# Linear attention with a table-decoded FFN: prologue with four tiles open at once, later decode, nine pairs moved to ScalarE, last chunks in two steps

**Trace summary.** One profiled execution on the slowest core, in us unless ns is written; L12 is line 12 of the kernel. 1 busy time (PEld: TensorE's weight loads), 2 busy tenths in 40 slices (PEclk: granted clock), 3 DMA queues, 4 the chain that ended last, 5 costly groups with the idle time before them and its releaser, 6 DMA issues.

```text
span 2086.8 us, 30831 instructions; the slowest of 8 cores (2084.4 to 2086.8 us)
## 1 busy us (share of the span) xinstructions
PE 2052.5 (98%) x10049; PEld 952.4 (46%) x10049; DVE 1801.6 (86%) x2237; ACT 1864.1 (89%) x1166; POOL 172.4 (8%) x289
## 2 busy tenths in 40 slices
PE   5999999999999999999999999999999999999998
PEld 2444444444444444444444444444444444444443
DVE  4668888898999888998988898899898989989897
ACT  5799999899999899998899889999898989888896
POOL 1200000000000000001000000000001012111111
PEclk9999999999999999999999999999999999999999
DMA  9992143333444433449343454545444668778763
GB/s 222 197 197 76 67 122 122 102 119 113 131 132 122 116 103 116 132 133 188 97 138 132 144 170 142 162 151 153 161 151 153 161 207 227 221 197 227 209 186 111
DMA packets 150527, 313.49 MB, mean 150 GB/s; under 512 B 76386, under 2 KB 76514, under 8 KB 146146
## 3 DMA queue, kind: packets, MB, share of 16 engines
q1 hardware_dynamic: 110770, 176.25, 27.3%
q0 software_dynamic: 39600, 135.28, 26.3%
HBM read 253.82 MB, written 74.97 MB: 158 GB/s over the span
## 4 chain that ended last, share of the span: by engine, by line
PE 90%; DVEq 3%; DVE 2%; ACT 2%; DMA 1%; issue 1%; ACTq 0%; POOL 0%; POOLq 0%
PE kvb L1015 24%; PE pp L531 13%; PE pp L513 13%; PE kvb L1043 7%; PE ps_o L513 6%; PE ps_o L531 6%; PE pp L1015 5%; PE pp L996 3%; PE pp L1043 3%; PE kvb L1029 2%; DVEq L406 2%; PE ps_o L996 2%; PE ps_o L1043 1%; DMA wk_bf<-wk 1%; ACT pln L368 1%; PE kvb L567 1%
## 5 line engine op out<-in xcount | busy, mean ns | idle before, releaser
L368 ACT ACTIVATE pln<-gi,bi 128x2048 uint16<-128x2048 bf16 x870 | 1689.3, 1996 | 150.9 <-DVE wdec L407 150.4
L407 DVE TENSOR_TENSOR wdec<-wdec,pln 128x2048 uint16<-128x2048 uint16 x903 | 1106.2, 1225 | 118.4 <-ACT pln L368 39.1
L1015 PE MATMUL kvb<-xown,wring 128*128 128x512 bf16 x2304 | 506.7, 379 | 0.0
L1015 PEld LDWEIGHTS kvb<-xown,wring 128*128 128x128 bf16 x2304 | 223.7, 98 | 262.5
L531 PE MATMUL pp<-wv_bf,xmid 128*128 128x512 bf16 x1024 | 231.5, 379 | 0.0
L513 PE MATMUL pp<-wk_bf,xmid 128*128 128x512 bf16 x1024 | 231.3, 379 | 0.0
L1043 PE MATMUL kvb<-w3r,hT 128*128 128x512 bf16 x820 | 201.0, 379 | 0.0
L337 POOL DMA_DIRECT2D gi<-gidx x110 | 69.4, 631 | 1542.1 <-ACT pln L368 1142.5
L531 PEld LDWEIGHTS pp<-wv_bf,xmid 128*128 128x128 bf16 x1024 | 100.3, 98 | 120.7
L513 PEld LDWEIGHTS pp<-wk_bf,xmid 128*128 128x128 bf16 x1024 | 96.9, 98 | 105.8
L1043 PEld LDWEIGHTS kvb<-w3r,hT 128*128 128x128 bf16 x820 | 80.2, 98 | 96.7
(11 more groups left out here) (120 smaller groups left out, 1621.5 us busy)
## 6 DMA issues: line engine op xcount, KB each, us to landing
gi<-gidx POOLq DMA_DIRECT2D x110, 512.0 KB, 4.3
wring<-wh SPq DMA_DIRECT2D x86, 512.0 KB, 3.8
wh<-wdec POOLq DMA_DIRECT2D x67, 512.0 KB, 3.9
xt<-xb SPq DMA_DIRECT2D x32, 1024.0 KB, 7.8
wh<-wdec SPq DMA_DIRECT2D x60, 512.0 KB, 3.7
w3r<-wh SPq DMA_DIRECT2D x41, 512.0 KB, 8.5
gi<-gidx SPq DMA_DIRECT2D x19, 512.0 KB, 7.7
wk_bf<-wk POOLq DMA_DIRECT2D x16, 512.0 KB, 31.3
```

What stands on the lines that cost most here:

```text
L368: scalar.activation(out[:], gi[k % 2][:].bitcast(BF16), AF.Abs, bias=bi8[:, p : p + 1], scale=rsc[p]).then_inc(s_pl, 1)
L407: vector.tensor_tensor(wdec[k % 2][:], wdec[k % 2][:], pln[(7 * k + m) % NS][:], ALU.min).then_inc(s_mn, 1)
L1015: i = tensor.matmul(bank[g % 6][:], wring[k % 3][:, dc * 128 : (dc + 1) * 128], xown[:, dc, h2 * 512 : (h2 + 1) * 512], start=(dc == 0), s ...
```

**Timings so far.**

| | before |
|---|---|
| time, median of 3 | 2090.08 us (2088.53 to 2090.8) |
| profiled execution, its time | 2089.45 us |
| its span, slowest core (all cores) | 2086.8 us (2084.4 to 2086.8) |
| TensorE (PE) busy | 2052.5 us, 98% |
| VectorE (DVE) busy | 1801.6 us, 86% |
| ScalarE (ACT) busy | 1864.1 us, 89% |
| one decode plane on ScalarE (line 368) | 1996 ns, 870 of them |
| one minimum on VectorE (line 407) | 1225 ns, 903 of them |
| one pair on VectorE (lines 382 and 385) | 753 + 813 ns |
| granted TensorE clock in the slices | 9 tenths or more in all 40 |

**Reference program.**

```python
xn = layernorm(x)
Q = relu(xn @ Wq.T + bq) * decay        # 16 heads of 128
K = relu(xn @ Wk.T + bk) * decay
V = xn @ Wv.T + bv
KV = einsum('bhnd,bhne->bhde', K, V); Ksum = K.sum(axis=2)
attn = (Q @ KV) / (Q . Ksum + 1e-6) @ Wo.T + bo
ffn = (silu(xn @ lut[gate_idx].T) * (xn @ lut[up_idx].T)) @ lut[down_idx].T   # 5504 hidden, 16-entry table
y = x + attn + ffn
```

**Patch.**

- Prologue: x tiles 0 to 3 are loaded in halves, ahead of the weights; column block 0 of wk waits for tile 0. Tiles 0 to 3 have K (then V) open in four PSUM banks at once, and go through each quarter of the weight block as it comes. Tile 4 joins in between. K and V of units 0 to 7 get buffers of their own, kfirst and vfirst.
- VectorE normalizes the first half of tiles 0 to 3 and evicts all second halves of transposes.
- Decode: in the prologue nothing is decoded before tile 4 is through; the lists of the K and V stage and all later ones stand 5 planes lower. Tiles 96 to 128 have two VectorE pairs in every second tile, not in three of four: nine pairs become nine ScalarE planes (900 in all, not 891).
- Later weight blocks: block 1 waits for x tile 5, wk block 2 for the KV work of unit 7.
- End: in the last quarter the final eight chunks are done as four chunks over all row tiles, and then four for each row tile.

```diff
 def vec_pairs(k):
...
-    return 1 if k % 4 == 3 else 2
+    return 2 if k % 2 else 1
...
 def planes_by_unit():
-    out, n = [], PL_PRO
+    out, n = [], 2
     for u in range(NU):
-        if u >= 4:
-            n += 1 if u < 7 else (4 if u % 5 == 0 else 3)
+        if u >= 5:
+            n += 2 if u < 7 else (4 if u % 5 == 0 else 3)
...
-PL_PRO = 8
...
+        kfirst = sb(esS, "kfirst", [128, 8, 512], BF16)
+        vfirst = sb(esS, "vfirst", [128, NVF, 4, 129], BF16)
...
+        def ln_norm_lead(vector, t):
+            x_t, xn = xts[x_slot(t)], xns[xn_slot(t)]
+            if t >= 3:
+                vector.wait_ge(s_t, 2 * (t - 2))
+            vector.tensor_scalar(xn[:, 0:1024], x_t[:, 0:1024], mv[:, 0:1], rstd[:, t % 2 : t % 2 + 1],
+                                 ALU.subtract, ALU.mult).then_inc(s_n0, 1)
...
+        def k_first(tensor, u, c):
+            if c == 0:
+                if u == 4:
+                    tensor.wait_ge(s_sc8, 1)
+                elif u in (5, 6):
+                    tensor.wait_ge(s_ve, (1, 3)[u - 5])
+                elif u == 7:
+                    tensor.wait_ge(s_ke, 6)
+                tensor.wait_ge(s_xa, u + 1)
+            elif c == 2:
+                tensor.wait_ge(s_xb, u + 1)
+            if u == 0:
+                tensor.wait_ge(s_wk0[c], 16)
+            for dc in range(4 * c, 4 * c + 4):
+                i = tensor.matmul(k_bank(u)[:], xT(u, dc), wk_bf[:, 0, dc, :],
+                                  start=(dc == 0), stop=(dc == DC - 1))
+            if c == 3:
+                i.then_inc(s_k, 1)
...
+                for t in range(4):
+                    sync.dma_start(out=xts[t][:, 0:1024],
+                                   in_=xb[t * 128 : (t + 1) * 128, 0:1024]).then_inc(s_xl[t], 16)
+                    sync.dma_start(out=xts[t][:, 1024:2048],
+                                   in_=xb[t * 128 : (t + 1) * 128, 1024:2048]).then_inc(s_x[t], 16)
...
-                sync.wait_ge(s_wv0[2], 16)
...
+                sync.wait_ge(s_wv0[0], 16)
...
                 gpsimd.drain().then_inc(s_cst, 1)
+                gpsimd.wait_ge(s_x[0], 16)
                 for c in range(4):
...
                     if j == 1:
-                        gpsimd.wait_ge(s_x[0], 32)
-                    elif j == 3:
-                        gpsimd.wait_ge(s_xn, 2 * OT)
+                        gpsimd.wait_ge(s_x[1], 32)
+                    elif j == 2:
+                        gpsimd.wait_ge(s_kv, 8)
...
                 own_pe(tensor, 0)
-                tensor.wait_ge(s_sc8, 1)
-                for t in range(3):
-                    k_mm(tensor, t, t + 1)
-                k_mm(tensor, 3)
-                v_mm(tensor, 0)
-                v_mm(tensor, 1)
-                kv_mm(tensor, 0)
-                v_mm(tensor, 2)
-                kv_mm(tensor, 1)
-                v_mm(tensor, 3, 4)
-                kv_mm(tensor, 2)
-                for u in range(4, NU):
-                    k_mm(tensor, u, u + 1 if u < 7 else None)
+                k_first(tensor, 0, 0)
+                own_pe(tensor, 1)
+                k_first(tensor, 1, 0)
+                k_first(tensor, 0, 1)
+                k_first(tensor, 1, 1)
+                own_pe(tensor, 2)
+                for c in range(2):
+                    k_first(tensor, 2, c)
+                for u in range(3):
+                    k_first(tensor, u, 2)
+                own_pe(tensor, 3)
+                for u in range(3):
+                    k_first(tensor, u, 3)
+                for c in range(4):
+                    k_first(tensor, 3, c)
+                for u in range(4):
+                    v_first(tensor, u, 0)
+                for u in range(4):
+                    if u == 3:
+                        own_pe(tensor, 4)
+                    v_first(tensor, u, 1)
+                for c in range(4):
+                    k_first(tensor, 4, c)
+                for c in range(2):
+                    v_first(tensor, 4, c)
+                for u in range(5):
+                    v_first(tensor, u, 2)
+                for u in range(5):
+                    if u == 3:
+                        own_pe(tensor, 5)
+                    v_first(tensor, u, 3)
...
+                    c1 = NCH - 4 if q == 3 else NCH - 8
+                    for c in range(NCH - 8, c1):
+                        for t in range(8):
+                            mm(t, c)
                     for t in range(8):
-                        for c in range(NCH - 8, NCH):
+                        for c in range(c1, NCH):
                             i = mm(t, c)
                         i.then_inc(s_d, 1)
```

More of the change, by code:

```diff
@@ L32 @@
 NW3 = 6
+NVF = 6
 LN_EPS = 1e-5
@@ L203, in build @@
         esS = contextlib.ExitStack()
-        sb(esS, "pad_s0", [128, 3, DC, 512], BF16)
+        sb(esS, "pad_s0", [128, 2, DC, 512], BF16)
+        kfirst = sb(esS, "kfirst", [128, 8, 512], BF16)
+        vfirst = sb(esS, "vfirst", [128, NVF, 4, 129], BF16)
+        sb(esS, "pad_s2", [128, 992], BF16)
         xt12 = [sb(esS, f"xt{i}", [128, D], F32) for i in (1, 2)]
@@ L252, in build @@
         obank = [pp[1], ps_o]
-        kbank = [pp[0], kvb[2], kvb[3]]
+        kfirst_bank = [kvb[2], kvb[3], pp[0], pp[1], kvb[0], kvb[2], pp[0], kvb[2]]
+        vfirst_bank = [kvb[2], kvb[3], pp[0], pp[1], kvb[1], kvb[3], pp[1], kvb[3]]
         ps_u = kvb[4][:].bitcast(BF16).rearrange("p (a b) -> p a b", a=8)
@@ L269, in build @@
         s_x = [sem(f"s_x{i}") for i in range(4)]
+        s_xl = [sem(f"s_xl{i}") for i in range(4)]
         s_wk0 = [sem(f"s_wk0{i}") for i in range(4)]
@@ L277, in build @@
         s_xn = sem("s_xn")
+        s_n0 = sem("s_n0")
+        s_n1 = sem("s_n1")
         s_t = sem("s_t")
@@ L416, in ln_stats @@
             x_t = xts[x_slot(t)]
-            vector.wait_ge(s_x[x_slot(t)], 16 * x_round(t))
+            if t < 4:
+                vector.wait_ge(s_xl[t], 16)
+            else:
+                vector.wait_ge(s_x[x_slot(t)], 16 * x_round(t))
             for c in range(4):
+                if t < 4 and c == 2:
+                    vector.wait_ge(s_x[t], 16)
                 vector.bn_stats(st6[:, c, :], x_t[:, c * 512 : (c + 1) * 512])
@@ L426, in ln_scale @@
             if t >= 2:
-                vector.wait_ge(s_xn, 2 * (t - 1))
+                vector.wait_ge(s_n1, t - 1)
             r = rstd[:, t % 2 : t % 2 + 1]
@@ L438, in ln_norm_act @@
                 scalar.wait_ge(s_t, 2 * (t - 2))
-            for g in range(2):
+            for g in range(1 if t < 4 else 0, 2):
                 scalar.activation(xn[:, g * 1024 : (g + 1) * 1024],
@@ L442, in ln_norm_act @@
                                   bias=nbias[:, t % 2 : t % 2 + 1],
-                                  scale=rstd[:, t % 2 : t % 2 + 1]).then_inc(s_xn, 1)
+                                  scale=rstd[:, t % 2 : t % 2 + 1]).then_inc(s_n1 if g else s_n0, 1)
         def own_evict_a(scalar, t):
@@ L447, in own_evict_a, with own_evict_b @@
             scalar.copy(xT_half(t, 0), ps_t[:]).then_inc(s_xa, 1)
[L449 to L455, removed]
+        def own_evict_b(vector, t):
+            vector.wait_ge(s_t, 2 * t + 2)
+            vector.tensor_copy(xT_half(t, 1), ps_u).then_inc(s_xb, 1)
         def own_pe(tensor, t):
@@ L459, in own_pe @@
             for g in range(2):
-                tensor.wait_ge(s_xn, 2 * t + g + 1)
+                tensor.wait_ge(s_n1 if g else s_n0, t + 1)
                 if t:
@@ L482, in xT_dma @@
         def xT_dma(sync, p):
-            sync.wait_ge(s_xn, 2 * p + 2)
+            sync.wait_ge(s_xn, 2 * (p - OT) + 2)
             if p >= OT + 2:
@@ L488, in k_bank, with k_buf, v_buf, v_first @@
         def k_bank(u):
-            return kbank[u % 3] if u < 8 else kvbank[2 * (u - 8) % 3]
+            return kfirst_bank[u] if u < 8 else kvbank[2 * (u - 8) % 3]
         def v_bank(u):
-            return pp[1] if u < 8 else kvbank[(2 * (u - 8) + 1) % 3]
-        def k_mm(tensor, u, nxt=None):
-            t, j = unit(u)
[L496 to L501, removed]
+            return vfirst_bank[u] if u < 8 else kvbank[(2 * (u - 8) + 1) % 3]
+        def k_buf(u):
+            return kfirst[:, u, :] if u < 8 else kbuf[u % 2][:]
+        def v_buf(u):
+            return vfirst[:, u % NVF, :, :] if u < 8 else vbuf[u % 2][:]
+        def k_first(tensor, u, c):
[16 more added lines that the diff above has]
+                i.then_inc(s_k, 1)
+        def v_first(tensor, u, c):
+            if c == 0:
+                if u < 4:
+                    tensor.wait_ge(s_ke, u + 1)
+                elif u > 4:
+                    tensor.wait_ge(s_ve, (2, 4, 6)[u - 5])
+            if u == 0:
+                tensor.wait_ge(s_wv0[c], 16)
+            for dc in range(4 * c, 4 * c + 4):
+                i = tensor.matmul(v_bank(u)[:], xT(u, dc), wv_bf[:, 0, dc, :],
+                                  start=(dc == 0), stop=(dc == DC - 1))
+            if c == 3:
+                i.then_inc(s_v, 1)
```

(148 more changed lines are left out.)

**Estimate beforehand.** The prediction took TensorE as the bound, with idle time to win in the first 103 us and the tail. Gains of 11 and 1.5 us summed to 12.5, from 2090.1 to 2077.6; it predicted 2078 us, range 2070 to 2087.

**Outcome.** Run time went up by 1.5%.

The change makes the kernel slower: 2124.03 us (median of 4, lowest 2116.72) against 2089.66 us, a ratio of 1.0152 with a 95% interval of 1.0128 to 1.0176. The forecast was 2078 us.

A forecast was written before the change was run, and what follows sets the result against it.

The forecast's parts named there:

- ScalarE's idle time would take up its new planes: Output stage: ScalarE's 14 more planes, 28 us, fit in the 58 us it idled behind VectorE, relieved of nine pairs.
- 6 us of room: Output stage's end: finishing in two steps gives the last decoded tile 28 matmuls, 6 us, more.
- The strongest way to a slower end: Tail and prologue: 14 planes do not fit, last tile 15 us later, prologue brings 2 us: 2094 us; slower 0.08.
- 11 us gained in the prologue: Prologue: unit 8's K starts at about 91 to 92 us, not 102.69, a gain of 11 us.
- up to 15 us were to be won between 61.9 and 79.7 us: Prologue: decode moved behind these tiles closes most of TensorE's second gap, 15 us at the most.
- by 33 us about 6 us more matmul work: Prologue: each weight chunk serves up to four open tiles, so TensorE does about 6 us more matmul work by 33 us.
- DMA as a floor of 80 to 90 us: Prologue: sixteen chunks, eight x tiles and small loads, needed before unit 8's V, take 80 to 90 us.
- 1.5 us from the two-step end: Tail: TensorE's 2.8 us wait for the last decoded tile shrinks, stores come closer together; 1.5 us gained.

**Why the prediction was wrong.**

The forecast was 12.5 us gained, to 2078 us: 11 in the prologue and 1.5 in the tail. Measured were 34 us lost, 2124 us. The step that cost most is the one on the tail.

- **That ScalarE's idle time would take up its new planes.** The forecast counted 14 more planes (28 us) against 58 us in which ScalarE waited for VectorE, and took VectorE's relief by nine pairs as making room. But neither engine decodes freely there: VectorE stops at a fixed number of planes and then waits for TensorE before each quarter's evictions, and ScalarE can run only a few buffers ahead of it. With nine planes more in all and five less at every limit, 62 instead of 48 planes were left when the third quarter's evictions began. At 2.0 us each these 14 are 28 us behind that point; measured, the last minimum came 25 us later, and with 6 us of room from the two-step end the stage grew by 20.2 us. ScalarE's idle time behind VectorE stayed, 60.5 us against 58.0. **The main cause of the slower time is this pair: decode moved back against limits that were not moved with it.** The runs that show it have plain copies for the transposing DMAs, which left the output stage of the changed kernel at 434.1 us and its time at 2117.5 us. Raising the three limits by 3, 7 and 11 planes, and nothing else, took the output stage from 434.1 to 411.0 us and the time from 2117.5 to 2098.5 us. Moving the nine pairs alone, in the kernel before, made the output stage 16.7 us longer and the time 2106.3 us (one execution). With the decode put back and the new prologue kept, the output stage took 411.0 us. What the five late planes cost is not measured alone: the last minimum came 25 us later with the whole change and 15.2 with the pairs alone, so about 10 us are left for them, some 6 of which the two-step end takes back.

- **The strongest way to a slower end** named just this, 14 planes that do not fit, a last tile 15 us late and 2 us gained in the prologue, at 2094 us. The mechanism was right, its size too small: the last minimum came 25 us late. Its own terms, 15 less 6 of room less 2, give 2097 us. A slower end had a chance of 0.08, and nothing but the idle time spoke for so little. The plane counts in the lists, 891 - 843 against 900 - 838, were there to be subtracted.

- **11 us gained in the prologue.** Measured: 2.6 us lost. Two steps failed. The larger one is that up to 15 us were to be won between 61.9 and 79.7 us, where the chain of the kernel before runs through decode planes and a layernorm. TensorE was not idle there, it worked on other tiles meanwhile: it was busy for 15.4 of these 17.8 us, as the windows of the kernel before show (window, us, busy us and instructions of PE, PEld, DVE, ACT and POOL, granted clock, DMA share, GB/s):

```profile
60.00:70.00 10.00, 9.25 (x74) 5.34 (x72) 6.08 (x12) 8.73 (x9) 0.00 (x0) 1.00 1.02 205
70.00:80.00 10.00, 7.83 (x46) 3.95 (x45) 7.12 (x14) 3.79 (x5) 0.00 (x0) 0.93 1.02 214
```

  Of the 28 us that TensorE stood idle ahead of unit 8, 23 lay ahead of 33 us. The other step is "by 33 us about 6 us more matmul work". By then the changed kernel had done 16 K matmuls against 12 and the transposes of three tiles against two, 1.8 us of work more. TensorE's in-order queue holds tile 1's transposes behind K of tile 0, which waits for the first wk chunk until 22.7 us (17.8 before, since wk now waits for tile 0), and VectorE's statistics of the next tile stand behind the eviction of these transposes. At 57.5 us both kernels had done the same 96 matmuls of K and V. From there to unit 8 the changed kernel took 47.3 us and the one before 45.0 (slowest cores): V of the open tiles ends late and together, and the roots of tiles 5 and 6 (the step of a layernorm on ScalarE) stand behind V evictions and decode planes in ScalarE's queue. Taking tile 5's layernorm out of that place gave back only 1.6 us of the start of unit 8, less than the spread of the cores; tile 4's x, landed at 51 us, is then the next wait. That order and landing hold the prologue is read from the traces; how much each does was not settled.

- **DMA as a floor of 80 to 90 us.** As an amount this was about right: DMA's share is 0.61 from 80 to 90 us and 0.01 from 90 to 100. But the start of unit 8 did not follow it, it came at 104.8 us, later than the forecast's 91 to 92. The forecast also put at nothing what the new wait on wk block 2 does behind it: 4.9 us lost between unit 8 and the output stage. With block 2 of wv loaded ahead of that wait, and the limits raised in both, this stretch fell from 1574.8 to 1570.2 us, as it was before the change (1569.8).

- **1.5 us from the two-step end.** Too low, and the only gain that came: wherever the decode was in time, the output stage took 411.0 us against 413.9, so the 2.8 us wait went and the closer stores cost nothing that shows.

With the limits raised, block 2 of wv first and tile 5's layernorm early, the changed kernel (with plain copies) takes 2089.6 us (ratio 1.0020, 0.9990 to 1.0050): what is left of the change is then neither a gain nor a loss that can be measured.

On moving work between these engines, the Trainium skill (Perfetto Trace Analysis, Optimizing Scalar/DVE Operations) says that offloading to ScalarE may make sense if VectorE is saturated. In this case VectorE was near that condition, 90% busy in the output stage before (359.9 of 399 us), yet with the limits left as they were the offload of nine pairs cost 16.7 us in that stage. With the limits raised to fit, it cost nothing there that shows (411.0 us, as with the pairs put back).

**What to carry to other kernels.**

When a fixed schedule counts units of work, a change of how many units there are, or of where they start, moves every limit in it: subtract how many are left at the last limit, multiply by the price of one, and compare that with the time left, before anything is said of idle engines. Idle time of an engine that is coupled to another through a few buffers is no room by itself; ask first what lets the other one go on. Nor is a stretch in which the chain of waits runs through another engine idle time of the first: read that engine's own busy time there before it is counted as gain. When tiles are held open to use each arriving chunk, everything that their evictions stand in front of in an in-order queue is held with them, the next tiles' preparation above all.

**What the runs showed of the hardware.**

- A stall can cost more than its length. After TensorE had stood for 4.45 us in the changed kernel, the next sixteen matmuls took 6.54 us, where such a group takes 3.6; the granted clock from 178.3 to 184.9 us was 0.55, near the lower of its two levels (1.2 and 2.4 GHz), and 1.00 from 185 to 192 us. With the limits raised alone, a stall of 2.95 us at the same place was followed by a group of 3.61 us at a granted clock of 1.00. With block 2 of wv first as well, the stall was gone and the stretch back at its length.
- Weight loads issued by GpSimd delay index loads issued by SyncE. While the held-back weights came in (DMA share 1.00 from 140 to 170 us), the index loads that SyncE issued from 90 to 200 us took 11.1 us in the median and up to 18.2 us to land, against a median of 7.0 us for all its index loads of that run. With block 2 of wv loaded earlier, their median from 100 to 200 us fell from 10.3 to 7.1 us. The Trainium skill (DMA: Bandwidth & Descriptors, Issuing engines are not separate DMA queues) says that DMAs of all issuing engines run on the same 16 DMA engines and interleave; the trace agrees.
